# Two score banks and a four-bank ring in both attentions over 512 keys

## The chip, the cores and the metric

The kernel runs on one NeuronCore of a Trainium2 chip. The core has a matrix engine (TensorE, PE in the profile; its weight loads are the row PEld), a vector engine (VectorE, DVE), a scalar engine (ScalarE, ACT), a general engine (GpSimd, POOL) and an engine that issues transfers (SyncE, SP). Matmuls write into PSUM, eight banks of 128 x 512 numbers of 32 bits; VectorE and ScalarE read them there. Each engine runs its own instructions strictly in the order in which they are written, and waits for others by semaphores: a counter that an instruction raises when it ends, and that another waits for. The metric is the device time of one execution in microseconds, lower being better.

## The reference

The program computes four layers over `x` of 4 x 512 tokens of 256 numbers, each layer a cross-attention and a feed-forward part, each added to `x` after a layer norm. The change touches the attentions of layers 1 and 3. Both take queries from the normed `x` and keys and values from a context of 4 x 512 rows of 192 numbers, and have 16 heads, of 64 numbers in layer 1 and of 16 in layer 3:

```
q = split(x @ Wq), k = split(context @ Wk), v = split(context @ Wv)     # per head
sim  = einsum("bhid,bhjd->bhij", q, k) * dim_head ** -0.5               # 512 x 512 per batch and head
attn = softmax(sim, axis=-1)
out  = einsum("bhij,bhjd->bhid", attn, v)
x    = x + out.reshape(b, n, inner) @ Wo + bo
```

Layer 3 adds biases to q, k and v as well. The other six parts (a single-head attention, an attention over image, context and prompt, three routed feed-forwards and a ternary one) are the same in both kernels.

## The kernel before, in words

The sublayers run one after the other. Each is a block in which the program of every engine is written out by hand; what one engine does beside another is set by semaphores alone.

`wide_head_attention` (layer 1, from line 446) and `narrow_head_attention` (layer 3, from line 1269) are built alike. The work is cut into 256 units: 4 batches, 16 heads, 4 blocks of 128 queries. For each unit u

- TensorE forms the scores, 128 x 512, in one bank (`scores`, two matmuls on lines 616 and 617 in the wide one, one on line 1481 in the narrow one);
- VectorE takes the negated row maximum (`maximum`, lines 744 and 1640);
- ScalarE takes the exponential into `probs`, and reads out its row sum (`exp`, lines 687 and 1557: an ACTIVATE and an ACTIVATION_READ_ACCUMULATOR);
- VectorE inverts the sum (`invert`), GpSimd multiplies the row by it (lines 554 and 1421);
- TensorE turns the unit with four transposes into one bank (`turn`, lines 623 and 1488);
- ScalarE keeps the turned unit, rounded (`keep_turned`, lines 679 and 1549), and VectorE the rest that rounding left (`keep_low`, lines 739 and 1635);
- TensorE multiplies both with the values, for two units at a time, in two halves (`mix`, lines 639 and 1505), and the result is merged and projected.

The loop over slots i sets every engine's order. TensorE does turn(i-5), scores(i), half a mix of older units, then the projections that `extras` puts in this slot. VectorE does maximum(i), invert(i-2), keep_low(i-5), with the extras before or behind. In the narrow kernel ScalarE does keep_turned(i-5), then exp(i-1), then extras; in the wide one the extras, exp(i-1), then keep_turned(i-5).

The eight banks are shared out in one line of each function (455 and 1278): `S_SETS` banks for scores, taken in turn; `T_BANKS`, a ring for turned units and the projections of q, k, v and the output, taken in the order in which TensorE writes them; two `O_BANKS` for mixes. Two waits follow from it. `scores(u)` waits until exp(u - S_SETS) is done, which frees its bank. `ring_bank` waits until as many items of the ring have been freed as stood before the one NT places back; VectorE frees an item when it has taken its last part.

In the wide kernel a packet (two heads, 8 units) has its q, k and v projected during the packet before, in slots 1, 3 and 5 of each eight, and outputs after every four packets. In the narrow kernel q and k come for 8 heads at a time, v for a batch in two parts, outputs four at a time after a batch.

Of the kernel before, what the change touches and what calls it, by code (L numbers as in the profile page):

```python
# [445 lines left out]
def wide_head_attention(nc, k, wq, wk, wv, wo, bo, results):  # L446
# [5 lines left out]
    P_UNITS = 2 * BT  # L452
    UNITS, PACKETS = BATCH * heads * BT, BATCH * CHUNKS
    GROUP = 4
    S_SETS, T_BANKS, O_BANKS = 3, [3, 4, 5], [6, 7]
    NT = len(T_BANKS)
    PROBS, PAIR, LAG = 5, 2, 5
    MIX_LAG = LAG + PAIR + 3
# [810 lines left out]
def narrow_head_attention(nc, k, scratch, wq, wk, wv, wo, bo, bq, bk, bv):  # L1269
# [5 lines left out]
    B_UNITS = heads * BT  # L1275
    O_UNITS, C_UNITS = B_UNITS // 2, B_UNITS // 4
    UNITS, OCTETS = BATCH * B_UNITS, 2 * BATCH
    S_SETS, T_BANKS, O_BANKS = 3, [3, 4, 5], [6, 7]
    NT = len(T_BANKS)
    PROBS, PAIR, LAG = 5, 2, 5  # L1280
    MIX_LAG = LAG + PAIR + 1
# [1365 lines left out]
def build(nc, a, out):  # L2647
    with ExitStack() as ctx:
# [51 lines left out]
        def L1_xattn(w):  # L2700
            wide_head_attention(nc, k, w["Wq"], w["Wk"], w["Wv"], w["Wo"], w["bo"], results_of())
# [32 lines left out]
        def L3_xattn(w):  # L2734
            routing.close()
            narrow_head_attention(nc, k, scratch("narrow_parts", [2 * BATCH, 2, 2, P, SEQ]), w["wq"], w["wk"], w["wv"], w["wo"], w["bo"], w["bq"], w["bk"], w["bv"])
# [23 lines left out]
```

## Time and profile before

| | us |
|---|---|
| median of 3 runs | 3562.36 (3562.09 to 3567.62) |
| the profiled execution | 3567.64 |
| its span (first to last instruction) | 3566.1 |
| TensorE busy | 2839.8 (80%) |
| VectorE busy | 2441.0 (68%) |
| ScalarE busy | 1808.7 (51%) |
| first and last score of the wide attention (line 616) | 659.0, 1255.5 |
| first and last score of the narrow attention (line 1481) | 3027.5, 3397.4 |

Times in the profile count from the start of the span. The shares are means over eight sublayers with different limits, so they say little about one of them; the two stages of the change are read from their own stretches. Matmuls are pipelined, and the ends that the profile gives them are modelled: starts are the safer numbers.

### The profile page before, as it was taken

To read this page: it belongs to the slowest core of one execution; us is meant where nothing else is said; L and a number is where in the kernel's file an instruction comes from. 1 tells how busy PE (TensorE), PEld (TensorE's weight loads), DVE (VectorE), ACT (ScalarE), POOL (GpSimd) and SP (SyncE) were. 2 spreads that over 40 slices of the span, in tenths; PEclk is the share of its full clock that TensorE was granted. 3 is DMA by queue.
4 is the path that set the end of the run, shared out by engine and by line. 5 is a ranking of instruction groups with operands and counts; after the bars stand their busy time and mean duration, and the time that the engine had idled before them with its cause. 6 is when DMAs were issued, how large, how long until landed. Compare 5 with 4: busy or idle time off the path is not lost. (4 is left out here: it accounts for less than half of the span.)

```text
span 3566.1 us, 52443 instructions
## 1 busy us (share of the span) xinstructions
PE 2839.8 (80%) x17500; PEld 2441.5 (68%) x17500; DVE 2441.0 (68%) x5257; ACT 1808.7 (51%) x3713; POOL 1198.5 (34%) x1120
## 2 busy tenths in 40 slices
PE   7739995799999944999389999999636783999946
PEld 4529995577777743999367777778615672888833
DVE  4427775688887863777556666667684452999978
ACT  1105552577777722555156566666333231888933
POOL 0045554422222215555432122112104444444410
PEclk9859997899999976999699999999757896999968
DMA  4034553000000004554200000000004324333110
GB/s 130 0 109 163 168 166 111 18 16 13 16 16 13 16 1 146 171 166 136 88 13 13 14 14 13 14 14 14 24 25 146 76 54 86 83 60 72 37 37 23
DMA packets 161830, 222.30 MB, mean 62 GB/s; under 512 B 22608, under 2 KB 125256, under 8 KB 161632
## 3 DMA queue, kind: packets, MB, share of 16 engines
q1 hardware_dynamic: 134944, 180.33, 17.4%
q0 software_dynamic: 12288, 25.31, 2.9%
q10 hardware_dynamic: 14400, 14.16, 1.2%
q8 instruction: 107, 1.75, 0.2%
q14 instruction: 91, 0.75, 0.1%
HBM read 153.75 MB, written 48.71 MB: 57 GB/s over the span
## 5 line engine op out<-in xcount | busy, mean ns | idle before, releaser
L2306 ACT ACTIVATE banks<-banks,bias 128x384 f32<-128x384 f32 (+1 forms) x352 | 202.2, 574 | 460.5 <-PE banks L2239 460.0
L2383 DVE CAST a_hi<-banks 128x384 fp32r<-128x384 f32 (+1 forms) x352 | 203.7, 579 | 274.6 <-ACT banks L2306 270.6
L946 POOL TENSOR_SCALAR probs<-probs,inv 128x1088 f32<-128x1088 f32 x128 | 150.2, 1173 | 571.5 <-DVE inv L1237 571.5
L554 POOL TENSOR_SCALAR probs<-probs,inv 128x512 f32<-128x512 f32 x256 | 177.2, 692 | 423.9 <-DVE inv L749 423.9
L2251 PE MATMUL banks<-w_hi,a_hi 128*128 128x256 f32 x1120 | 315.4, 282 | 0.0
L2251 PE MATMUL banks<-w_hi,a_lo 128*128 128x256 f32 x1120 | 315.4, 282 | 0.0
L2251 PE MATMUL banks<-w_lo,a_hi 128*128 128x256 f32 x1120 | 315.3, 281 | 0.0
L2239 PE MATMUL banks<-x_hi,w_hi 128*128 128x384 f32 (+1 forms) x704 | 256.8, 365 | 6.6 <-DVE x_lo L2353 5.5
L2239 PE MATMUL banks<-x_lo,w_hi 128*128 128x384 f32 (+1 forms) x704 | 248.6, 353 | 0.0
L2239 PE MATMUL banks<-x_hi,w_lo 128*128 128x384 f32 (+1 forms) x704 | 248.4, 353 | 0.0
L744 DVE TENSOR_REDUCE neg_max<-banks 128x1 f32<-128x512 f32 x256 | 175.5, 685 | 104.4 <-PE banks L617 104.3
L1421 POOL TENSOR_SCALAR probs<-probs,inv 128x512 f32<-128x512 f32 x256 | 177.1, 692 | 200.0 <-DVE inv L1645 200.0
L1216 DVE TENSOR_TENSOR probsT_lo<-banks,probsT_hi 128x512 fp32r<-128x512 f32 (+1 forms) x320 | 201.2, 633 | 20.3 <-ACT probsT_hi L1136 13.1
L2251 PEld LDWEIGHTS banks<-w_hi,a_lo 128*128 128x128 f32 x1120 | 214.7, 192 | 0.0
L2251 PEld LDWEIGHTS banks<-w_lo,a_hi 128*128 128x128 f32 x1120 | 211.7, 189 | 2.5
L2251 PEld LDWEIGHTS banks<-w_hi,a_hi 128*128 128x128 f32 x1120 | 211.1, 188 | 2.9
L2385 DVE TENSOR_TENSOR a_lo<-banks,a_hi 128x384 fp32r<-128x384 f32 (+1 forms) x352 | 204.7, 582 | 12.1
L687 ACT ACTIVATE probs<-banks,neg_max 128x512 f32<-128x512 f32 x256 | 176.3, 689 | 22.0 <-DVE neg_max L744 20.1
L1557 ACT ACTIVATE probs<-banks,neg_max 128x512 f32<-128x512 f32 x256 | 178.1, 696 | 17.4 <-DVE neg_max L1640 17.0
L2232 PE MATMUL banks<-ident,rows 128*128 128x128 f32 x280 | 50.5, 297 | 170.9 <-DMA rows<-choice_rows,gather_at 77.7
L1640 DVE TENSOR_REDUCE neg_max<-banks 128x1 f32<-128x512 f32 x256 | 173.4, 678 | 18.4 <-PE banks L1481 15.5
L1063 PE MATMUL banks<-ident,probs 128*128 128x128 f32 x1152 | 173.0, 279 | 10.5 <-POOL probs L946 10.5
(406 smaller groups left out, 8991.9 us busy)
## 6 DMA issues: line engine op xcount, KB each, us to landing
xT<-in_L_ffn_W SPq DMA_DIRECT2D x26, 1024.0 KB, 7.9
raw<-in_L_ffn_fc_w SPq DMA_DIRECT2D x18, 1024.0 KB, 6.7
xT<-in_L_ffn_fc_w SPq DMA_DIRECT2D x18, 1024.0 KB, 8.1
raw<-in_L_ffn_W SPq DMA_DIRECT2D x18, 1024.0 KB, 6.8
rows<-sorted_x SPq DMA_DIRECT2D x36, 384.0 KB, 3.3
sorted_y<-y ACTq DMA_DIRECT2D x36, 384.0 KB, 2.5
k_hi<-k_hi SPq DMA_DIRECT2D x32, 272.0 KB, 3.6
k_hi<-k_hi SPq DMA_DIRECT2D x64, 128.0 KB, 2.3
```

The source lines that it names most:

```text
L554: pool.tensor_scalar(probs[:, u % PROBS, :], probs[:, u % PROBS, :], inv[:, u % 8:u % 8 + 1], 1.0, ALU.mult, ALU.mult).then_inc(normed, 1)
L687: act.activation(probs[:, u % PROBS, :], k.ps[:, u % S_SETS, :], ACT.Exp, bias=neg_max[:, u % 8:u % 8 + 1], accum_out=den[:, u % 8:u % 8 + ...
L744: dve.tensor_reduce(neg_max[:, u % 8:u % 8 + 1], k.ps[:, u % S_SETS, :], AX.X, ALU.max, negate=True).then_inc(maxed, 1)
L1216: dve.tensor_tensor(pT_lo[to], src, pT_hi[to].bitcast(F32), ALU.subtract).then_inc(ring_free, 1)
L1421: pool.tensor_scalar(probs[:, u % PROBS, :], probs[:, u % PROBS, :], inv[:, u % 8:u % 8 + 1], 1.0, ALU.mult, ALU.mult).then_inc(normed, 1)
L1557: act.activation(probs[:, u % PROBS, :], k.ps[:, u % S_SETS, :], ACT.Exp, bias=neg_max[:, u % 8:u % 8 + 1], accum_out=den[:, u % 8:u % 8 + ...
L1640: dve.tensor_reduce(neg_max[:, u % 8:u % 8 + 1], k.ps[:, u % S_SETS, :], AX.X, ALU.max, negate=True).then_inc(maxed, 1)
L2239: mm = pe.matmul(k.ps[:, UP_BANK + f % UPS, :B], w[u][:, c, f * P:(f + 1) * P], x[:, u, c, :], start=m == 0, stop=m == len(terms) - 1)
L2251: mm = pe.matmul(k.ps[:, DOWN_BANK + 2 * u + t // 2, t % 2 * D:(t % 2 + 1) * D], x[f % RING][:, t * P:(t + 1) * P], w[u][:, f, :], start=f ...
L2306: act.activation(up_of, up_of, act_fn, bias=bias[:, u, f:f + 1]).then_inc(act_done, 1)
L2383: dve.tensor_copy(a_hi[f % RING][:], up_of).then_inc(hi_done, 1)
L2385: dve.tensor_tensor(a_lo[f % RING][:], up_of, a_hi[f % RING][:].bitcast(F32), ALU.subtract).then_inc(split_done, 1)
```

## The change

One line in each of the two functions. Scores get two banks, 0 and 1, instead of three; the ring gets four, 2 to 5, instead of 3 to 5. No instruction is added, removed or moved on any engine. What follows from the two numbers: `scores(u)` waits for exp(u-2) where it waited for exp(u-3), and an item of the ring waits for the fourth item before it to be freed where it waited for the third.

```diff
@@ wide_head_attention
-    S_SETS, T_BANKS, O_BANKS = 3, [3, 4, 5], [6, 7]
+    S_SETS, T_BANKS, O_BANKS = 2, [2, 3, 4, 5], [6, 7]
     NT = len(T_BANKS)
@@ narrow_head_attention
-    S_SETS, T_BANKS, O_BANKS = 3, [3, 4, 5], [6, 7]
+    S_SETS, T_BANKS, O_BANKS = 2, [2, 3, 4, 5], [6, 7]
     NT = len(T_BANKS)
```

## Rows read from the trace of the kernel before

**Rows 1.** Busy time by stretch: stretch, its length, busy (instructions) per engine, PEclk, DMA.

```profile
664.00:1262.00 598.00, 575.47 (x3504) 469.20 (x3503) 493.35 (x1011) 442.78 (x987) 177.16 (x256) 1.00 0.06 15
3036.00:3403.00 367.00, 364.02 (x2477) 313.94 (x2476) 346.50 (x809) 329.25 (x799) 175.10 (x253) 1.00 0.29 61
```

**Rows 2.** Line 1481: duration in ns (least, median, most), first and last start.

```profile
L1481 PE MATMUL banks<-k_both,q_alone x256: 473/478/793, 3027.5 to 3397.4; 128*128 128x512 f32 x128
```

**Rows 3.** Timeline, narrow, plain steps: start, length, engine, line, operation, [idle before, releaser].

```profile
3200.67 0.48 PE L1481 MATMUL banks<-k_both,q_alone 128*128 128x512 f32 x1
3200.99 0.67 DVE L1640 TENSOR_REDUCE neg_max<-banks 128x1 f32<-128x512 f32 x1
3201.03 0.19 ACT L1557 ACTIVATION_READ_ACCUMULATOR probs<-banks,neg_max 128x1 f32 x1
3201.12 0.19 PEld L1505 LDWEIGHTS banks<-probsT_hi,v_both 128*128 128x128 f32 x1 [0.28 <-DVE probsT_lo L1635]
...
3202.24 0.67 DVE L1640 TENSOR_REDUCE neg_max<-banks 128x1 f32<-128x512 f32 x1
```

**Rows 4.** Timeline, narrow, from one score to a later read-out.

```profile
3145.90 0.47 PE L1481 MATMUL banks<-k_both,q_alone 128*128 128x512 f32 x1
...
3146.68 0.60 PE L1488 MATMUL banks<-ident,probs 128*128 128x128 f32 x4
...
3147.03 0.48 PE L1481 MATMUL banks<-k_both,q_alone 128*128 128x512 f32 x1
...
3147.39 0.60 ACT L1549 ACTIVATE probsT_hi<-banks 128x512 fp32r<-128x512 f32 x1
...
3147.87 0.70 ACT L1557 ACTIVATE probs<-banks,neg_max 128x512 f32<-128x512 f32 x1
...
3148.44 0.22 ACT L1557 ACTIVATION_READ_ACCUMULATOR probs<-banks,neg_max 128x1 f32 x1
```

**Rows 5.** Timeline, start of the narrow stage.

```profile
3029.61 0.19 ACT L1557 ACTIVATION_READ_ACCUMULATOR probs<-banks,neg_max 128x1 f32 x1
...
3029.85 0.29 PEld L1481 LDWEIGHTS banks<-k_both,q_alone 128*128 128x128 f32 x1 [1.46 <-ACT probs L1557]
...
3038.11 0.48 PE L1481 MATMUL banks<-k_both,q_alone 128*128 128x512 f32 x1
```

**Rows 6.** Timeline, narrow, around the projection of q for the next octet.

```profile
3065.92 0.48 PE L1481 MATMUL banks<-k_both,q_alone 128*128 128x512 f32 x1
...
3068.63 0.69 ACT L1532 ACTIVATE parts<-banks,bq 128x512 fp32r<-128x512 f32 x1 [0.25 <-PE banks L1443]
3068.79 0.48 PE L1481 MATMUL banks<-k_both,q_alone 128*128 128x512 f32 x1
...
3069.93 0.48 PE L1481 MATMUL banks<-k_both,q_alone 128*128 128x512 f32 x1
```

**Rows 7.** Groups of instructions from 3020 to 3410: count | busy, mean ns | idle before.

```profile
L1532 ACT ACTIVATE parts<-banks,bk 128x512 fp32r<-128x512 f32 x7 | 4.8, 690 | 6.4 <-PE banks L1443 6.4
```

**Rows 8.** TensorE's waits from 655 to 1265: us in total, times, longest.

```profile
PE banks L576 <- DVE q_both L716: 12.4, 23, 0.5
PE banks L584 <- DVE k_lo L724: 6.7, 23, 0.3
```

**Rows 9.** Timeline, wide, from the second score behind q to k.

```profile
885.97 0.48 PE L616 MATMUL banks<-k_hi,q_both 128*128 128x512 f32 x1
...
886.24 0.19 ACT L687 ACTIVATION_READ_ACCUMULATOR probs<-banks,neg_max 128x1 f32 x1
...
886.88 0.28 PE L639 MATMUL banks<-probsT_lo,v_both 128*128 128x256 f32 x1
...
887.70 1.98 PE L576 MATMUL banks<-ctxT,wk 96*128 96x512 f32 x4 [0.54 <-DVE q_both L716]
```

**Rows 10.** The attention of layer 2, busy table as in rows 1.

```profile
2000.00:2100.00 100.00, 92.57 (x565) 79.03 (x564) 70.53 (x155) 62.71 (x152) 19.95 (x17) 0.93 0.05 12
```

**Rows 11.** The same attention, TensorE's weight loads: longest waits from 1815 to 2530.

```profile
PEld banks L1040 <- DVE probsT_lo L1216: 53.1, 14, 4.2
```

## The prediction

> **What bounds the kernel now.** I read first the busy time of each engine in the two stages that the edit touches, then the order of single instructions in each, then who waits for whom. Outside lines 455 and 1278 nothing changes, and those lines set only the two attentions over 512 keys: the wide one (16 heads of 64, from line 446) and the narrow one (16 heads of 16, from line 1269). The busy table [rows 1] is to show two different situations. In the wide stage TensorE is busy 575.5 us of 598 while VectorE has 493.4 and ScalarE 442.8: TensorE is the bound. In the narrow stage TensorE (364.0 of 367), VectorE (346.5) and ScalarE (329.3) are all nearly full: three engines run in step, and whatever delays one of them is hard to make good.
>
> Each stage does 256 units (128 queries against 512 keys for one head). The narrow stage's 256 scores start from 3027.5 to 3397.4 [rows 2], 369.9 us for 255 steps. Where no projection falls, a step takes 1.25 us, the distance of two row maxima on VectorE (3200.99 to 3202.24) [rows 3]: VectorE sets the pace there, and TensorE waits 0.28 us for its low half at every second unit. TensorE has a lead: the score of 3200.67 ends at 3201.15 and its maximum begins only at 3202.24, 1.09 us later.
>
> **What the edit does to the order.** No engine's instruction order moves. Two sets of waits get other values, and banks another number. (a) scores(u) waits for exp(u-2) instead of exp(u-3). (b) whatever takes a bank of the ring (a turned unit, a projection) waits for the fourth one before it to be freed, instead of the third.
>
> **Part (a) in the narrow stage: a new wait.** In rows 3 the score of 3200.67 is two behind the unit whose exponential's sum is read out from 3201.03 to 3201.22. So today it starts 0.55 us before the event that it would have to wait for. It cannot simply slip 0.55 us into the lead, because TensorE works in order. Behind the waiting score stand the mix of an older unit, then the next turn (four transposes). ScalarE's order is: keep the turned unit, then the next exponential. That closes a loop of waits: exp(i-3), scores(i-1), mix, turn(i-5), keep(i-5), exp(i-1). It advances two units, where with three sets it advanced three. Its length is read where ScalarE waited for nothing but the turn [rows 4]: score start 3145.90 to turn start 3146.68 is 0.78; the turn takes 0.60; keep begins at 3147.39, 0.11 after; the exponential at 3147.87, 0.48 after that; its sum is read out by 3148.66, 0.79 after its start. From read-out to the waiting score's weights takes 0.05: 3029.80 to 3029.85, one of the few places where a score does wait for exp today [rows 5]. Together 2.81 us per two units, 1.40 per unit, against 1.25 now. With three sets the same loop allows 2.81 / 3 = 0.94, so it never shows. VectorE still has 1.40 - 1.25 = 0.15 per unit to spare, and falls to waiting for scores.
>
> Not every step is plain. Twelve q and k projections (seven each [rows 7], two of the fourteen in the first six steps) and six of v (two for each later batch) sit in a step; so do twelve output projections, four in a row after each of three batches. A step with a projection takes 3068.79 - 3065.92 = 2.87 [rows 6], longer than the new wait, and stays. The step behind it took 3069.93 - 3068.79 = 1.14 because TensorE ran ahead, and would now wait: ScalarE has to round q until 3069.32 (0.53 after the score began), then keep 0.48, exponentiate and read out 0.79 and signal 0.05, in all 1.85. Behind a v or an output projection ScalarE has nothing more to do: the turn ends 0.24 after the score began (3146.68 + 0.60 against 3147.03, rows 4), then 0.11 + 0.48 + 0.79 + 0.05, in all 1.67. The sum of 255 steps:
> - the first 6 steps, taken as unchanged, to the score of 3038.11 [rows 5]: 10.6;
> - 18 pairs of a projection's step and the one behind it: 12 x (2.87 + 1.85) + 6 x (2.87 + 1.67) = 83.9;
> - 12 output steps and three behind them: 12 x 2.87 + 3 x 1.67 = 39.4;
> - the remaining 255 - 6 - 36 - 15 = 198 steps x 1.40 = 277.2.
>
> The sum is 411 against 369.9: +41. Behind k the loop has caught up with itself for two steps (some 0.5 less, six times), so I take +38. Bounds: if keep follows the turn 0.05 sooner and the score is released at the end of the exponential instead of its read-out (0.10 sooner), the loop is 2.66, 1.33 a unit: 198 x 0.07 = 14 less, +24. If each restart of TensorE costs another 0.15 us, 2.96: 198 x 0.075 = 15 more, +53.
>
> **Parts (a) and (b) in the wide stage: about even.** Here TensorE is the bound, so its waits count. Today it loses 12.4 us in 23 waits of k's projection for q's bank and 6.7 us in 23 waits of v's projection for k's bank [rows 8]; (b) removes both, 0.54 + 0.29 us per packet of 8 units. (a) adds two: ScalarE holds the exponential back behind the halves of q (and k), so the second score behind a projection now starts too early. The score of 885.97 would have to wait for the read-out that ends at 886.43: until 886.48, +0.51. The last mix of that unit then starts at 887.39 instead of 886.88, and k's projection 0.12 later (the distance of two mix matmuls), at 887.51, against 887.70 today, when it waits for q's bank [rows 9]. So the new wait takes the place of the old one, and 0.19 is left over. The same happens between k and v: +0.51 on the score less the 0.19 already gained is 0.32, where 0.29 of waiting goes: nothing to 0.15 gained. Over 31 packets some 3 to 6 us are gained; filling at the start and the last ten units, which run without projections as in the narrow stage, give 2 to 3 back. I take -2, with bounds of -10 (all three waits free the time that they cost, half of the new ones hidden) and +12 (the new waits 31 x 1.02 = 31.6 less the 19.1 removed).
>
> **Sum.** +38 - 2 = +36 us. The profiled execution took 3567.64 us (span 3566.1 and 1.5 around it), at the top of the runs shown, whose median is 3562.36. On that median: 3598 us.
>
> **Rivals.**
> 1. The wide stage pays as well: both new waits stay whole, and the transposes behind them arrive late on ScalarE too. For it speaks that TensorE has no slack there; against it that in rows 9 the old wait ends 0.19 after the new one would. +12 to +32 there: 3612 to 3632. Chance 9%.
> 2. Faster, the other side: the loop of two units is no longer than two VectorE steps. The place is the chain of rows 4, the deciding point 2 x 1.25 = 2.50 us: below it VectorE remains the bound, the narrow stage stays at 369.9, and the wide one gains up to 12.4 + 6.7 = 19 us. 3543 to 3562. For it: the ends of matmuls are modelled, so 0.60 + 0.11 could be shorter. Against: 0.3 us would have to be missing in a chain read from starts, and starts are measured. Chance 5%.
> 3. The clock drops. Today TensorE's short waits (0.28 us at every second unit, rows 3) leave the granted clock of the narrow stage at 1.00 [rows 1], that is 2.4 GHz. In the attention between, where TensorE waits up to 4.2 us [rows 11], it is 0.93 over 100 us [rows 10]. New waits of 0.26 at each unit are of the first kind. If the clock did fall to 1.2 GHz, a unit's 1.13 us of TensorE work (3145.90 to 3147.03, rows 4) would become 2.26, and 198 x (2.26 - 1.25) = 200 us would be added: about 3760. Chance 4%. The Trainium skill ("TensorE: Matmul & The Clock Gate", section "A second HAM failure mode: psum-queue depth-cycling") states that cycling through PSUM banks with frequent brief idle times between groups of matmuls makes the clock swing between its two levels; by that rule the change would lose the time of this rival. The narrow stage, which cycles its banks with such waits already, contradicts it so far.
> 4. Nothing changes by more than can be told, for instance because a wait not seen here already enforces two sets. Rows 3 show scores starting before the event, so 2%.
>
> **How the numbers follow.** The forecast has 80%; its own range is 3562 + 24 - 10 = 3576 to 3562 + 53 - 2 = 3613. I widen it to 3574 to 3622, which takes in half of rival 1 and a shorter loop, and leaves out about 2 in 10 (rivals 2 and 3, half of rival 1, tails). About 0.2% (7 us) is what a measurement of this kernel can tell from no change. Faster by more: 0.05 (rival 2). Within: 0.02. Slower: 0.93.
>
> **What would show it.** In the changed kernel's trace, scores of line 1481 wait for ScalarE's line 1557 some 200 times, 0.2 to 0.3 us each; maxima of line 1640 wait for scores about as often and begin within 0.1 us of the score's end; TensorE's waits for line 1635 at every second unit are gone; plain steps are 1.37 to 1.43 us; the narrow scores span about 408 us. In the wide stage the waits of lines 576 and 584 for VectorE vanish, line 616 waits for line 687 some 0.5 us at about 50 places, and the stage's length changes by less than 10 us. A plain narrow step still at 1.25, or a wide stage longer by 20, would prove the forecast wrong, as would a granted clock below 1.00 in either stage.

## The result and the profile after

The changed kernel takes 3605.14 us (median of 4 runs, 3603.58 to 3606.51) against 3564.6 us for the kernel before (4 runs, 3562.09 to 3567.62): a ratio of 1.0113, with a 95% interval from 1.0096 to 1.0131. It is slower by some 40 us; 36 were forecast. The profiled executions span 3603.1 and 3566.1 us.

The first and last score of each stage say where the time is (view of one line: duration in ns, first and last start). Of the kernel after:

```profile
L616 PE MATMUL banks<-k_hi,q_both x256: 467/478/796, 659.4 to 1250.6; 128*128 128x512 f32 x128
```

```profile
L1481 PE MATMUL banks<-k_both,q_alone x256: 466/497/796, 3022.0 to 3435.7; 128*128 128x512 f32 x128
```

The narrow stage's scores span 413.7 us where they spanned 369.9 [rows 2]: +43.8. The wide stage's span 591.2 us where they spanned 596.5: -5.3. Together +38.5. The rest of the program has the same code, and its length differs from one profile to another by up to 11 us, as told at the end; so the experiments below are compared by these two spans. Where a stage has the same code in several kernels, its span repeats within 1.4 us: the narrow one takes 368.5 to 369.9 us in the kernel before, e1, e5, e7, e9 and e10, the wide one 590.6 to 591.5 in the kernel after, e1, e2, e3, e4 and e8. A smaller difference between two spans says nothing.

The busy table of the kernel after, in the columns of [rows 1] (stretch, length, TensorE, its weight loads, VectorE, ScalarE, GpSimd, granted clock, DMA):

```profile
664.00:1257.00 593.00, 576.63 (x3513) 471.05 (x3512) 494.79 (x1012) 444.29 (x987) 177.28 (x256) 1.00 0.06 15
3031.00:3441.00 410.00, 384.36 (x2480) 320.49 (x2479) 358.59 (x809) 332.87 (x801) 175.36 (x253) 1.00 0.28 55
```

In the narrow stretch all three busy engines now have more gaps: TensorE 26 us where it had 3, VectorE 51 where it had 20, ScalarE 77 where it had 38. TensorE's gaps are only half of its loss. Its busy time has grown by 20 us too, with the same instructions: where a score waits, it no longer overlaps the matmul ahead of it. In [rows 4] the score of 3147.03 begins 0.25 before the turn ends; the released scores below begin after a gap of 0.24 to 0.26. The granted clock stays at 1.00, that is 2.4 GHz, in both.

Two plain steps of the narrow stage, from the timeline of the kernel after:

```profile
3190.21 0.50 PE L1481 MATMUL banks<-k_both,q_alone 128*128 128x512 f32 x1 [0.26 <-ACT probs L1557]
...
3190.74 0.69 DVE L1640 TENSOR_REDUCE neg_max<-banks 128x1 f32<-128x512 f32 x1 [0.22 <-PE banks L1481]
...
3191.01 0.60 PE L1488 MATMUL banks<-ident,probs 128*128 128x128 f32 x4
...
3191.37 0.50 PE L1481 MATMUL banks<-k_both,q_alone 128*128 128x512 f32 x1
...
3191.71 0.60 ACT L1549 ACTIVATE probsT_hi<-banks 128x512 fp32r<-128x512 f32 x1 [0.40 <-PE banks L1488]
...
3192.20 0.68 ACT L1557 ACTIVATE probs<-banks,neg_max 128x512 f32<-128x512 f32 x1
...
3192.77 0.20 ACT L1557 ACTIVATION_READ_ACCUMULATOR probs<-banks,neg_max 128x1 f32 x1
...
3193.03 0.50 PE L1481 MATMUL banks<-k_both,q_alone 128*128 128x512 f32 x1 [0.24 <-ACT probs L1557]
```

The loop of waits can be read down these lines. A released score at 3190.21; its turn 0.80 later; the turn kept at 3191.71, 0.10 after the turn's end, with ScalarE idle for 0.40 before it because of line 1488; the exponential 0.49 later; its sum read out by 3192.97; the next-but-one score at 3193.03, again released by line 1557. That is 2.82 us for two units, and the median of all pairs of plain steps is 2.82 as well. The maximum at 3190.74 begins 0.03 after its score ends: the lead of 1.09 in [rows 3] is gone.

The waits of the kernel after say the same in sums (engine, line, waited for: us in total, times, longest). First TensorE's weight loads in the narrow stage, which carry the semaphore waits, and ScalarE there; then TensorE in the wide stage:

```profile
PEld banks L1481 <- ACT probs L1557: 58.3, 132, 1.9
```

```profile
ACT probsT_hi L1549 <- PE banks L1488: 57.6, 103, 2.1
```

```profile
PE banks L616 <- ACT probs L687: 16.0, 50, 1.2
```

In the narrow stage of the kernel before, TensorE's weight loads waited longest for the low half, and none of these waits is left:

```profile
PEld banks L1505 <- DVE probsT_lo L1635: 27.3, 89, 0.9
```

In the wide stage the waits of [rows 8] are gone: no line of the view names 576 or 584 with VectorE. In their place stand 50 waits of line 616 for the exponential. The place of [rows 9] in the kernel after:

```profile
887.09 0.19 ACT L687 ACTIVATION_READ_ACCUMULATOR probs<-banks,neg_max 128x1 f32 x1
...
887.33 0.50 PE L616 MATMUL banks<-k_hi,q_both 128*128 128x512 f32 x1 [0.28 <-ACT probs L687]
...
888.26 0.28 PE L639 MATMUL banks<-probsT_lo,v_both 128*128 128x256 f32 x1
...
888.38 0.59 PE L576 MATMUL banks<-ctxT,wk 96*128 96x512 f32 x1
```

The score starts 0.05 after the read-out ends at 887.28, and k's projection follows the last mix by 0.12 with no wait of its own, as the prediction had it.

### The profile page after: what moved, and what is told of

The parts are those of the page before. It is cut to its first block and busy times, and to the rows that moved or that the text cites. A ratio compares the mean times of both kernels' runs of the same rounds, so it can differ in the third digit from the quotient of the medians.

```text
span 3603.1 us, 52443 instructions
## 1 busy us (share of the span) xinstructions
PE 2868.6 (80%) x17500; PEld 2455.3 (68%) x17500; DVE 2454.6 (68%) x5257; ACT 1813.2 (50%) x3713; POOL 1199.3 (33%) x1120
## 5 line engine op out<-in xcount | busy, mean ns | idle before, releaser
L1549 ACT ACTIVATE probsT_hi<-banks 128x512 fp32r<-128x512 f32 x256 | 153.5, 600 | 60.1 <-PE banks L1488 57.6
```

## The experiments

Two theories stood against each other. The loop: with two score banks the chain exp, score, mix, turn, keep, exp advances two units instead of three, and its length is what a step costs; the order in which the engines do things decides it. The stall: a score that has to wait costs TensorE that wait, in whatever order. e1 and e2 take the change apart; e3, e4 and e8 change an order and keep the banks of the changed kernel; the others try the same in the kernel before and in the wide stage.

**e1, the wide attention alone.** The narrow function keeps the line of before.

> Only the wide attention has two score banks and four ring banks; the narrow one is as before. If the two stages are independent, the scores of line 616 span 591 us (596.5 before), those of line 1481 370 us, and the whole is about 5 us shorter than before. If the narrow stage's loss had anything to do with the wide one (where its transfers start, the clock), one of the two lengths is off by more than 3 us.

Measured: wide 590.6 us (658.4 to 1249.0), narrow 368.5 us (3012.4 to 3381.0). Timed: 3557.54 us against 3563.18, ratio 0.9985, interval 0.9975 to 0.9994. Both spans are within 1.5 us of what was expected, so the stages are independent. The wide half of the change is a small gain of its own; the loss is all in the narrow half.

**e2, the narrow ring at three banks.**

```diff
# narrow_head_attention
-    S_SETS, T_BANKS, O_BANKS = 2, [2, 3, 4, 5], [6, 7]
+    S_SETS, T_BANKS, O_BANKS = 2, [3, 4, 5], [6, 7]
```

> The changed kernel, but in the narrow attention the ring keeps three banks (3, 4, 5); bank 2 is left unused. Theory of the loop (exp, score, mix, turn, keep, exp over two units): the scores of line 1481 span 414 us as with four banks, within 2, since no wait for the ring was seen there. Rival, the fourth bank matters in the narrow stage too: the span is longer than 417 us, with waits of TensorE for lines 1635 or 1594.

Measured: 413.7 us (3020.8 to 3434.5), the same as with four, and no wait of TensorE for lines 1635 or 1594. The ring's fourth bank does nothing in the narrow stage; part (a) carries all of the 43.8.

**e3, ScalarE's exponential first.** In the narrow loop over slots:

```diff
-                if 0 <= i - LAG < UNITS:
-                    keep_turned(i - LAG)
                 if 1 <= i <= UNITS:
                     exp(i - 1)
+                if 0 <= i - LAG < UNITS:
+                    keep_turned(i - LAG)
```

> The changed kernel, but in the narrow attention ScalarE does exp(i-1) ahead of keep_turned(i-5) in each slot. Theory of the loop: the two-unit loop through the turn is opened (score to maximum to exponential alone is 0.52 + 0.67 + 0.04 + 0.79 + 0.05 = 2.07 per two units), but another closes between ScalarE and VectorE: exp 0.68 to keep, keep 0.59 and 0.05 to keep_low 0.59, maximum 0.67, 0.04 to exp: 2.62 per two units. Plain steps 1.31 us, narrow scores 380 to 390 us. Rival, a score that has to wait simply costs TensorE its idle time whatever ScalarE's order is: 410 us or more.

Measured: 388.8 us (3011.6 to 3400.3). 25 of the 44 us come back with the same banks, by the order of one engine. What holds it now is read in its timeline near the end of the stage:

```profile
3344.86 0.69 ACT L1557 ACTIVATE probs<-banks,neg_max 128x512 f32<-128x512 f32 x1
...
3345.54 0.59 ACT L1549 ACTIVATE probsT_hi<-banks 128x512 fp32r<-128x512 f32 x1
...
3346.16 0.69 DVE L1635 TENSOR_TENSOR probsT_lo<-banks,probsT_hi 128x512 fp32r<-128x512 f32 x1
...
3346.77 0.68 DVE L1640 TENSOR_REDUCE neg_max<-banks 128x1 f32<-128x512 f32 x1
...
3347.49 0.69 ACT L1557 ACTIVATE probs<-banks,neg_max 128x512 f32<-128x512 f32 x1
```

Exponential, keep (+0.68), keep_low (+0.62), maximum (+0.61), exponential (+0.72): 2.63 for two units, the loop that was expected at 2.62.

**e6, the same order with three sets.** The kernel before, with only this exchange.

> The kernel before (three score banks, three ring banks in both), but in the narrow attention ScalarE does exp(i-1) ahead of keep_turned(i-5). Theory: the loop exp, keep, keep_low, maximum, exp of 2.62 us per two units does not depend on the number of score banks: plain steps 1.31 us, narrow scores 380 to 388 us, 10 to 18 longer than before. Rival, with three banks the order is indifferent because VectorE is full anyway: 368 to 372 us.

Measured: 383.4 us (3027.1 to 3410.4), 13.5 more than before. So the loop of e3 does not depend on the number of score banks. With three banks the new order costs 13.5 us; with two it takes 25 us off, because it opens the longer loop; and of e3's 388.8 only some 5 us are left to the two score banks. Of these two orders of ScalarE that of the kernel before is the better one as long as scores run three units ahead.

**e4, scores ahead of the turn.** In the narrow loop of TensorE:

```diff
-                if 0 <= i - LAG < UNITS:
-                    turn(i - LAG)
                 if i < UNITS:
                     scores(i)
+                if 0 <= i - LAG < UNITS:
+                    turn(i - LAG)
```

> The changed kernel, but in the narrow attention TensorE does scores(i) ahead of turn(i-5) in each slot. Theory of the loop: now the turn stands behind the waiting score of its own slot, and the loop advances one unit instead of two: 0.24 + 0.60 + 0.11 + 0.48 + 0.79 + 0.05 = 2.27 us a step and no mix in it; narrow scores 560 to 620 us. Rival, the loss is TensorE's wait for the exponential itself: TensorE does the same work in nearly the same order, 405 to 425 us.

Measured: 727.5 us (3020.3 to 3747.7), nearly twice the 369.9. The theory of the stall, which allowed 405 to 425, is out. The loop now advances one unit, as its timeline shows where the clock is full:

```profile
3263.16 0.50 PE L1481 MATMUL banks<-k_both,q_alone 128*128 128x512 f32 x1 [0.94 <-DVE probsT_lo L1635]
...
3263.49 0.60 PE L1488 MATMUL banks<-ident,probs 128*128 128x128 f32 x4
...
3264.13 0.60 ACT L1549 ACTIVATE probsT_hi<-banks 128x512 fp32r<-128x512 f32 x1 [0.54 <-PE banks L1488]
3264.62 0.68 ACT L1557 ACTIVATE probs<-banks,neg_max 128x512 f32<-128x512 f32 x1
...
3265.19 0.20 ACT L1557 ACTIVATION_READ_ACCUMULATOR probs<-banks,neg_max 128x1 f32 x1
...
3265.45 0.50 PE L1481 MATMUL banks<-k_both,q_alone 128*128 128x512 f32 x1 [0.89 <-DVE probsT_lo L1635]
```

This step is 2.29 us, against 2.27 expected; the fifteen that begin in the first stretch of the table below, at the full clock, take 2.26 to 2.79 us, 2.45 on average. (The row names line 1635 as the releaser, but the weight load of the same score waits 1.09 for line 1557 in this trace; the read-out ends at 3265.39, 0.06 before.) At 2.45 a step the 255 steps would take 624 us. The expected range of 560 to 620 was missed by much more than that, because the clock did what it did not do in the changed kernel. The busy table of e4, columns as above:

```profile
3250.00:3287.00 37.00, 26.43 (x156) 20.58 (x154) 23.98 (x52) 20.65 (x48) 9.98 (x15) 0.99 0.22 53
3290.00:3362.00 72.00, 59.50 (x215) 48.41 (x216) 35.30 (x74) 31.23 (x76) 16.13 (x24) 0.50 0.05 11
3605.00:3745.00 140.00, 115.19 (x415) 93.40 (x416) 67.15 (x139) 59.91 (x143) 31.95 (x47) 0.50 0.00 1
```

With TensorE idle 0.9 us in each step of 2.29, the granted clock fell to 0.50 for long stretches, and the matmuls in the loop grew: the median score of this run takes 792 ns instead of 497 in the changed kernel, and steps at that clock take 3.0 us.

**e8, the turn kept one slot later.** Scores ahead of the turn as in e4, but ScalarE and VectorE keep the unit turned in slot i in slot i+1, take that slot's projections there, and the mix comes one slot later (the loops of both engines run one slot longer for it):

```diff
-    MIX_LAG = LAG + PAIR + 1
+    MIX_LAG = LAG + PAIR + 2
# ScalarE (and VectorE's keep_low alike)
-                if 0 <= i - LAG < UNITS:
-                    keep_turned(i - LAG)
+                if 0 <= i - LAG - 1 < UNITS:
+                    keep_turned(i - LAG - 1)
# both
-                ... in extras(i):
+                ... in extras(i - 1) if i else ():
```

> The changed kernel, but in the narrow attention TensorE does scores(i) ahead of turn(i-5), ScalarE and VectorE keep the turned unit (and take the projections) one slot later, and the mix comes one slot later. Theory of the loop: it advances two units again, without the mix in it: 2.27 us per two units, 1.14 a step, below VectorE's 1.25; the step is VectorE's again, narrow scores 366 to 382 us with two score banks. Rival, two score banks cost TensorE its wait in any order: 405 us or more.

Measured: 387.2 us (3018.4 to 3405.6), 5 outside the expected range and 18 below the rival's. The plain runs are where they were expected: the last 47 steps take 1.28 us each, against 1.24 in the kernel before and 1.42 in the changed one, and the group of 16 units without projections 20.9 against 20.8. What the expectation left out are the steps around projections: the groups of 16 with v, q and k take 28.0 us against 25.3 to 25.8, and 28 waits of a score for the exponential (21.5 us) are left. Two score banks can come close to the pace of three in plain steps, if the order fits.

**e5, the wide ring at three banks.** Narrow as before; in the wide function `2, [3, 4, 5], [6, 7]`.

> Narrow attention as before; in the wide one two score banks, but the ring keeps three (3, 4, 5), bank 2 unused: part (a) alone. Theory that the new wait for the exponential mostly takes the place of the old wait for q's bank: k's projection starts when it did, v's a little later; line 616 spans 597 to 604 us (596.5 before, 591.2 with both parts), so that (a) costs 1 to 7 and (b) gives 6 to 12. Rival, the waits add up: 596.5 + 31 x 1.02 = 620 us or more.

Measured: 601.5 us (659.5 to 1261.0). Part (a) alone costs 5.0 in the wide stage, and (b) on top of it gives 10.3. The waits did not add up to 31.6; TensorE's waits for the exponential are 16.1 us in 51 places here, while those for q's bank are down from 17.1 to 4.6 us on the weight loads:

```profile
PE banks L616 <- ACT probs L687: 16.1, 51, 1.2
```

```profile
PEld banks L576 <- DVE q_both L716: 4.6, 22, 0.2
```

The new wait lies in front of the old one and covers nearly all of it, as forecast: between the ends, 16 units take 38.4 us here and 38.3 in the kernel before. Of the 5.0 that part (a) costs, 3.2 fall in the first 16 units (35.8 against 32.6) and 1.0 in the last (31.4 against 30.4).

**e7, the wide exponential ahead of the projections.** The new waits in the wide stage come from ScalarE, which keeps the halves of q and k before the exponential. So, on top of e1:

```diff
# wide_head_attention, ScalarE
-                for item in extras(i - 1):
-                    keep(item)
                 if 1 <= i <= UNITS:
                     exp(i - 1)
+                for item in extras(i - 1):
+                    keep(item)
```

> Narrow attention as before; the wide one with two score banks and four ring banks, and ScalarE does exp(i-1) ahead of what it keeps of the projections. Theory: the second score behind a projection waits because ScalarE holds the exponential behind the halves of q and k; with the exponential ahead these waits (16.0 us of TensorE in 50 places) go, and line 616 spans 572 to 582 us. Rival, the halves come later by the 0.7 us of an exponential, and the bank of q or the copies of k take the place of the wait: 588 us or more.

Measured: wide 570.0 us (660.0 to 1230.0), 26.5 below the kernel before. Timed: 3537.27 us against 3560.24, ratio 0.9932, interval 0.9915 to 0.9948. It beats both kernels. The gain is larger than the 19.1 us that [rows 8] hold, the most that rival 2 gave the wide stage: a packet's steps with k and v are 0.62 and 0.41 us shorter than in the kernel before, more than the 0.54 and 0.29 of those rows. The weight loads of the same two lines, ahead of the matmuls, had waited 28.5 us:

```profile
PEld banks L576 <- DVE q_both L716: 17.1, 23, 0.8
PEld banks L584 <- DVE k_lo L724: 11.4, 23, 0.5
```

What is left of the waits in its wide stage:

```profile
PE banks L616 <- ACT probs L687: 3.4, 14, 0.7
```

**e9 and e10, the same order without the fourth ring bank.** e9 is the kernel before with the exchange alone; e10 has two score banks too, and three in the ring.

> The kernel before with its three score banks and three ring banks; only, in the wide attention, ScalarE does exp(i-1) ahead of what it keeps of the projections. Theory: the order pays through the score waits of two banks, of which there are none here, and it keeps the halves of q later, so that the waits for the bank of q and k grow; line 616 spans 592 to 606 us (596.5 before, 570.0 with the order and the changed banks). Rival, the order alone gave the gain: 568 to 578 us.

> As the run before, but with two score banks in the wide attention and three in the ring (bank 2 unused). Theory that the fourth ring bank is needed for the gain: 585 to 605 us for line 616. Rival, the order and the bank count are independent (the order gave 21 us at four ring banks): 601.5 - 21 = 580 us or less.

Measured: e9 597.6 us (661.3 to 1258.9), e10 599.2 us (659.8 to 1259.0). Both lie in the expected ranges, and neither gains. In e9 the waits for the ring stand where they stood in [rows 8], though its expectation had them grow:

```profile
PE banks L576 <- DVE q_both L716: 12.6, 23, 0.6
PE banks L584 <- DVE k_lo L724: 6.8, 23, 0.3
```

In e10 the waits for the exponential are nearly gone, and those for the ring, of which e5's matmuls showed none, are back:

```profile
PE banks L616 <- ACT probs L687: 1.2, 3, 0.7
PE banks L576 <- DVE q_both L716: 12.5, 23, 0.5
```

The order saves 20.6 us with four ring banks (590.6 to 570.0) and 2.3 with three and two score banks (601.5 to 599.2). In the kernel before (596.5 to 597.6) the difference is within what the spans of one and the same code differ by. While one of the two waits is left, TensorE stands in it; only when both are gone does it gain.

## Why the prediction held, point by point

The time lay inside the range, and the loop was the cause. That the total came so near, 38.5 us in the two spans where 36 were forecast, is luck in part: the narrow stage lost 5.8 us more than forecast and the wide one gained 3.3 more, and the two misses cancel but for 2.5. By its steps:

- **The loop's length.** Read from the trace of before as 2.81 us for two units; 2.82 measured. The 198 plain steps, worked out from the score starts of the new trace, take 280.3 us, 1.416 each, where 277.2 was forecast. They do not come evenly, though: behind each released score the next starts on its own pace. A short step and a long one mostly follow each other, half of all plain steps are under 1.20 or over 1.62 us, and only 12 of the 198 lie between 1.37 and 1.43, where the prediction had every one. Some 200 short waits of a score, of 0.2 to 0.3 us, did not come either: the rows of the weight loads show 132, of 0.44 us on average, those of the matmuls 94, of 0.27. VectorE's maxima wait in 84 places, not 200.
- **Steps with a projection.** 2.89 with q or k, 2.90 with v, 2.87 with an output, where 2.87 was taken for all: the new wait is hidden there, as forecast. The step behind q and k is 1.74 (1.85 forecast), behind v 1.66 and behind outputs 1.60 (1.67).
- **The first six steps**, taken as unchanged at 10.6: 11.1.
- **The step that failed: the three microseconds taken off for a loop that has "caught up with itself" behind k.** The itemized sum was 411, and I took it down to 408. Measured is 413.7. Behind k the two steps after the waiting one take 1.28 and 1.64, just two plain ones: nothing was caught up. So there was nothing to take off, and the sum before it, +41, was the better number: +43.8 was measured. What that sum still lacks is in the plain steps (280.3 for 277.2, where 2.81 / 2 was taken as 1.40).
- **The wide stage.** -2 forecast, -5.3 measured, inside its bounds; the direction was right, the sizes were not. The working leaves 0.19 us a packet at k and nothing to 0.15 at v. Over 31 packets that is 6 to 11 us if the two add up, and at most 5 if the second is the whole; the 3 to 6 that it goes on with is neither. Nor does the bound of -10 follow from the waits that it names: 19.1 less half of 31.6 is 3.3. Measured from the starts of line 616, a packet between the ends is 0.35 us shorter, near the upper end of the 0.19 to 0.34 of the working: its step with k is 0.60 shorter and its step with v 0.39, where waits of 0.54 and 0.29 were to go, and the steps ahead of them are 0.28 and 0.32 longer, where new waits of 0.51 each were to come. The ends cost more than the 2 to 3 forecast: 3.6 in the first 16 units (36.2 us instead of 32.6) and 0.5 in the last 16 (30.9 instead of 30.4).
- **The rivals.** That the wide stage would pay as well did not happen. That the loop would be short enough for VectorE to stay the bound did not either. The clock stayed at 1.00 in the changed kernel, where TensorE stands idle 0.24 to 0.26 us at a released score; in e4, where it stood idle 0.9 us in each step, the clock fell to 0.50. The Trainium skill ("TensorE: Matmul & The Clock Gate", section "A second HAM failure mode: psum-queue depth-cycling") tells of a kernel that cycles through PSUM banks and whose clock swings between its two levels because of frequent brief idle times between groups of matmuls. The changed kernel's narrow stage, with a wait at every second score, does not show this; e4 does.
- **What else was to be seen.** The waits for line 1635 in the narrow stage and those of [rows 8] are gone; line 616 waits in 50 places, as named, 0.3 us each by the rows of the matmuls and 0.55 by those of the weight loads, where 0.5 was forecast. The narrow scores span 413.7 instead of about 408.

## What to carry to other kernels

A buffer count is a distance in a loop of waits: find the loop that runs through the wait (here score, turn, keep and exponential over three engines), add its starts up from the trace, divide by the units that it advances, and compare that with the pace of the busiest engine; going from three units to two costs the difference at every step, however idle the buffer looks. The same loop can be opened by the order of one engine as well as by a bank, so try the order before the buffers are moved. Where two waits lie one behind the other on the engine that is the bound, taking one away shows little or nothing until the other goes too: in the wide stage the order alone gave no gain (+1.1 us, within the noise), the banks alone -5.9 us, and both together -26.5.

## What the runs showed of the hardware

- The clock: in e4 TensorE worked about 1.4 us and stood still for about 0.9 in a step at the full clock, and its granted clock changed between 1.00 and 0.50 many times in 700 us, 0.67 on average from 3040 to 3700. In the kernel after, with gaps of about 0.25 us at the released scores of plain steps, it was 1.00 without a break from 3031 to 3441, and in e8 from 3030 to 3425. While it was at 0.50 in e4, from 3605 to 3745, TensorE's longer matmuls filled 115.2 us of 140.
- Signals between engines, from the lines above: from ScalarE's read-out to the waiting score 0.05 to 0.06 us; from the end of a turn to ScalarE 0.04 to 0.10; from a score's end to VectorE 0.03. The ends of matmuls are modelled, so the last two are less sure than the first.
- What lies between the two attentions has the same code in all twelve kernels. From the last score of the wide one to the first of the narrow one it took from 1761.2 us (e7) to 1772.3 (e4), without relation to the edits (before 1772.0, after 1771.4, e1 1763.4). What sets these 11 us was not tried. It is more than the wide half of this change is worth, and the reason why single profiles were compared by the spans of the two stages.
